# Weights centred later in the front, and SyncE's prologue copies in another order, in an audio tower on one core

**Profile.** One profiled execution on the slowest core, in us unless ns is written; L12 is line 12 of the kernel. 1 busy time (PEld: TensorE's weight loads), 2 busy tenths in 40 slices (PEclk: granted clock), 3 DMA queues, 4 the chain that ended last, 5 costly groups with the idle time before them and its releaser, 6 DMA issues. The chain is left out here.

```text
span 699.3 us, 15646 instructions
## 1 busy us (share of the span) xinstructions
PE 552.8 (79%) x5109; PEld 355.4 (51%) x5111; DVE 464.8 (66%) x970; ACT 455.0 (65%) x984; POOL 152.7 (22%) x159
## 2 busy tenths in 40 slices
PE   4405768999999999999999994639703868897996
PEld 2304334555566555656655542618602546665674
DVE  0697547876777877777787733675696677846354
ACT  1767755887877898887889773617632435664563
POOL 0403014353222333322233040311105002100000
PEclk9857979999999999999999996568955986889898
DMA  8000725344355443435544200000014211000000
GB/s 132 0 0 9 189 75 136 96 113 115 94 136 136 112 114 103 124 92 136 136 112 114 49 3 8 21 0 1 0 31 96 63 30 39 20 9 11 13 11 15
DMA packets 62934, 47.19 MB, mean 67 GB/s; under 512 B 28391, under 2 KB 56498, under 8 KB 62770
## 3 DMA queue, kind: packets, MB, share of 16 engines
q1 hardware_dynamic: 61642, 46.20, 27.0%
q10 hardware_dynamic: 1256, 0.53, 0.4%
HBM read 30.59 MB, written 15.72 MB: 66 GB/s over the span
## 5 line engine op out<-in xcount | busy, mean ns | idle before, releaser
L930 DVE TENSOR_REDUCE NM<-PS 128x2 f32<-128x510 f32 x256 | 169.3, 685 | 83.5 <-PE PS L707 81.8
L845 ACT ACTIVATE EX<-PS 128x512 f32<-128x512 f32 x256 | 148.2, 593 | 56.6 <-PE PS L716 54.4
L716 PE MATMUL PS<-QS,KS 99*128 99x256 bf16 x512 | 100.1, 279 | 6.8 <-DMA QS<-MT 5.8
L707 PE MATMUL PS<-KS,QS 96*128 96x255 bf16 x512 | 99.2, 276 | 4.1 <-DVE NM L930 2.8
L716 PEld LDWEIGHTS PS<-QS,KS 99*128 99x128 bf16 x512 | 38.4, 98 | 66.2 <-issue 40.5
L731 PE MATMUL PS<-EX,ones 128*32 128x256 f32 (+1 forms) x1024 | 69.5, 389 | 0.0
L731 PE MATMUL PS<-EX,V 128*32 128x256 f32 (+1 forms) x1024 | 68.7, 385 | 0.0
L707 PEld LDWEIGHTS PS<-KS,QS 96*128 96x128 bf16 x512 | 48.3, 99 | 16.8 <-DVE NM L930 8.3
L557 POOL TENSOR_TENSOR QR<-QR,QP 128x512 f32<-128x512 f32 x28 | 32.5, 1162 | 100.1 <-ACT QR L805 99.8
L1029 POOL TENSOR_TENSOR O<-AH 128x256 f32<-128x256 f32 x32 | 23.4, 731 | 141.6 <-DVE AH L951 141.6
L2089 DVE TENSOR_TENSOR WM<-PS,G 128x640 f32<-128x640 f32 x16 | 13.2, 823 | 39.5 <-PE PS L1782 39.5
(11 more groups left out here) (300 smaller groups left out, 1106.0 us busy)
## 6 DMA issues: line engine op xcount, KB each, us to landing
parts_scratch<-QP SPq DMA_DIRECT2D x32, 384.0 KB, 3.0
QS<-parts_scratch SPq DMA_DIRECT2D x32, 192.0 KB, 3.3
KS<-parts_scratch SPq DMA_DIRECT2D x32, 192.0 KB, 3.4
QS<-parts_scratch SPq DMA_DIRECT2D x32, 128.0 KB, 3.1
KS<-parts_scratch SPq DMA_DIRECT2D x32, 128.0 KB, 3.3
QS<-parts_scratch SPq DMA_DIRECT2D x32, 64.0 KB, 3.1
KS<-parts_scratch SPq DMA_DIRECT2D x32, 64.0 KB, 3.1
WF<-k SPq DMA_DIRECT2D x2, 657.0 KB, 6.9
```

The source lines that it names most:

```text
L707: mm = nc.tensor.matmul(PS[:, s % 2, NTP * j:NTP * j + NT], QS[t.p][0:STACK, s, TP * j:TP * j + TP], KS[t.p][0:STACK, s, 0:NT], start=True ...
L716: mm = nc.tensor.matmul(PS[:, 2 + s % 2, NTP * j:NTP * j + NTP], KS[t.p][:, ORDER[s], TP * j:TP * j + TP], QS[t.p][:, ORDER[s], :], start= ...
L845: nc.scalar.activation(EX[s // 4 % 2][:, s % 4].rearrange("p j t -> p (j t)"), PS[:, 2 + s % 2, :], ACT.Exp).then_inc(exps_ready, 1)
L930: nc.vector.tensor_reduce(NM[:, s, :], PS[:, s % 2, :].rearrange("p (j k) -> p j k", j=2)[:, :, 0:NT], AX.X, ALU.max, negate=True).then_in ...
```

**Starting point.**

| | before |
|---|---|
| median of 3 runs | 697.88 us (697.62 to 699.87) |
| the profiled execution: its own time, its span | 701.08 us, 699.3 us |
| busy share of the span: PE, DVE, ACT, POOL | 79%, 66%, 65%, 22% |
| PE busy from 0 to 64 us (front) | 21.2 us |
| PE busy from 80 to 95 us, from 95 to 112 us | 9.23 us, 14.59 us |
| PE busy from 150 to 300 us | 148.51 us, at a granted clock of 1.00 |

**Reference program.**

```python
interp  = cubic_interpolate_1d(signal, 0.25)
kw      = 0.5 * (windows + 1.3) ** 2 + 0.5 * exp(-0.5 * (windows - 0.7) ** 2)
M       = abs(fft(kw, axis=-1));  Mmax = max(M, axis=-1)
h       = soft_minimum(M * sigmoid(M - 0.12 * Mmax), 0.9 * Mmax)

q, k, v = x @ Wq, split(x @ Wkv)              # x = layernorm(h); 16 q/k heads of 16, 8 value heads of 32
attn    = softmax(q k^T / 4)                  # 255 x 255 for each of 16 heads
out     = (attn[even heads] - lam * attn[odd heads]) @ v
out     = (out - mean(out)) * rsqrt(var(out) + eps) * gamma + beta      # per value head
h       = h + (out * sigmoid(x @ Wg + bg)) @ Wout + bout
h       = h + mixture_of_experts(layernorm(h)); h = h + attention(layernorm(h)); h = h + experts(layernorm(h))
```

**Patch.** VectorE's two instructions that centre the value weights stand behind the second part's points instead of ahead of the first; ScalarE's rounding of the first 1024 weight columns, which needs them, stands behind the second part's exponential instead of ahead of the first part's squares. In SyncE's prologue the second signal's `park` stands between the two stack halves of the first signal, and the first signal's `max_rows` stands ahead of the last stack half of the second.

```diff
@@ scalar, front
-                act.wait_ge(values_centered, 1)
-                nc.scalar.copy(WS[:, 0, 0:NQKVG], WF[:, 0:NQKVG]).then_inc(weights_first, 1)
                 act.wait_ge(consts_made, 1)
                 for s, (n, u) in enumerate(((0, 0), (0, 1), (1, 0), (1, 1))):
                     act.wait_ge(points_ready, s + 1)
...
                     nc.scalar.activation(TG[part], TG[part], ACT.Exp, scale=-0.5).then_inc(terms_ready, 1)
+                    if s == 1:
+                        act.wait_ge(values_centered, 1)
+                        nc.scalar.copy(WS[:, 0, 0:NQKVG], WF[:, 0:NQKVG]).then_inc(weights_first, 1)
@@ vector, front
-                vec.wait_ge(weights_in, 32)
-                heads = WF[:, 2 * 256:3 * 256].rearrange("p (h v) -> p h v", v=VH)
-                chain.link(nc.vector.tensor_reduce(WM8[:], heads, AX.X, ALU.add))
-                nc.vector.scalar_tensor_tensor(out=heads, in0=WM8[:].unsqueeze(2).broadcast_to([128, 8, VH]), scalar=-1.0 / VH,
-                                               in1=heads, op0=ALU.mult, op1=ALU.add).then_inc(values_centered, 1)
-
                 vec.wait_ge(consts_in, 64)
...
                     nc.vector.tensor_tensor(TX[part], PS[:, value, :].rearrange("p (q t) -> p q t", q=4), TP2[part], ALU.add).then_inc(points_ready, 1)
+                    if s == 1:
+                        (the same wait and the same two instructions)
@@ sync, attention
                 def prologue():
-                    for c in range(2):
-                        park(Signal(0, c))
-                        for g in range(2):
-                            stack(Signal(0, c), g)
+                    park(Signal(0, 0))
+                    stack(Signal(0, 0), 0)
+                    park(Signal(0, 1))
+                    stack(Signal(0, 0), 1)
+                    stack(Signal(0, 1), 0)
                     max_rows(Signal(0, 0), 0)
+                    stack(Signal(0, 1), 1)
```

More of the change, by code:

```diff
@@ L423, in _ @@
                     nc.vector.tensor_tensor(TX[part], PS[:, value, :].rearrange("p (q t) -> p q t", q=4), TP2[part], ALU.add).then_inc(points_ready, 1)
+                    if s == 1:
+                        vec.wait_ge(weights_in, 32)
+                        heads = WF[:, 2 * 256:3 * 256].rearrange("p (h v) -> p h v", v=VH)
+                        chain.link(nc.vector.tensor_reduce(WM8[:], heads, AX.X, ALU.add))
+                        nc.vector.scalar_tensor_tensor(out=heads, in0=WM8[:].unsqueeze(2).broadcast_to([128, 8, VH]), scalar=-1.0 / VH,
+                                                       in1=heads, op0=ALU.mult, op1=ALU.add).then_inc(values_centered, 1)
                 for s, (n, u) in enumerate(((0, 0), (0, 1), (1, 0), (1, 1))):
```

**Forecast.** TensorE starves in serial stretches ahead of an attention loop where it is nearly always busy, so time won there should reach the end: 697.9 - 2.1 - 4.6 - 1.5 = 689.7 us, range 687.0 to 693.0.

**After the run.** Faster: a run takes 0.89% less time than it did.

| | before | after |
|---|---|---|
| median, runs on the same chips | 698.77 us (8 runs, 696.96 to 702.14) | 694.0 us (8 runs, 688.82 to 695.65) |
| ratio, 95% interval | | 0.9911 (0.9888 to 0.9934) |
| the profiled execution: time, span | 701.08 us, 699.3 us | 688.82 us, 687.0 us |

By the ratio the change takes 0.0089 x 698.77 = 6.2 us away (4.6 to 7.8); the two medians lie 4.8 us apart, near the lower end of that interval. The two profiled spans lie 12.3 us apart, which is not the effect: the profiled execution before is above its median, and the one after is the shortest of its eight. So traces are compared here by stages, and totals by medians.

What follows compares the result with a forecast made beforehand.

Steps and rivals of the forecast that it cites:

- 2.1 in the front: Front: VectorE's 3.2 us lost at the weights' DMA, less ScalarE's 1.05 us rounding, ends chain and transform 2.1 us sooner.
- 4.6 from the wait: Prologue: maxima rows sent at 87.7 us, not 92.88, spare TensorE 5.1 us; 4.6 taken because VectorE gains less.
- 1.5 from the clock: After the prologue's idle stretch TensorE ran 95 to 112 us at mean clock 0.80; without the gap, 1.5 us credited.
- main step: Prologue: rows of maxima sent when ready at 87.7 us land near 90.2; 4.6 us saved.
- VectorE's later readiness: Prologue: VectorE, busy with maxima until about 92 us, gains a little less than TensorE's 5.1 us; 4.6 taken.
- The rival: Prologue: parked transfer delays scores, rows queue anyway, last half-stack late; loses 4 us against front's gain, 700 us; slower 0.03.
- that chain: Front: ScalarE's chain, with its 1.05 us rounding now between parts 1 and 2; to end about 2.1 us sooner.

**Why the prediction held in its direction and gave too much.**

The main cause of the measured 6.2 us (4.6 to 7.8) is the order of SyncE's list. The first rows of maxima were ready at 87.7 us, but in the list they stood behind the second signal's two half-stacks, and these behind a 3.7 us wait for that signal's parked transfer to land (81.24 to 84.93):

```profile
80.70 0.54 SPq L595 DMA_DIRECT2D parts_scratch<-QP  x1
84.93 1.80 SPq L615 DMA_DIRECT2D QS<-parts_scratch  x3
```

The rows went out at 92.88, and TensorE, ScalarE and VectorE waited. With the new order alone, and the old front, the kernel took 694.24 us, 6.0 us less than before (4.0 to 8.1), and the first transposed scores came 21.7 us behind SyncE's first parking (its first write to the scratch tensor) instead of 26.9. With the front's edit alone it took 698.86 us, 1.3 us less (0 to 2.7).

The forecast was 8.2 us: 2.1 in the front, 4.6 from the wait, 1.5 from the clock. It was 689.7 us, range 687.0 to 693.0, from 697.9 us before; the ratio puts the changed kernel at 691.7 us on that base, inside the range, while the measured median, 694.0 us, stands beside a median of 698.77. Its main step, that rows sent when they are ready save 4.6 us, held; the traces give 5.2, and VectorE's later readiness, for which half a microsecond had been taken off, cost nothing that shows. The rival, that the parked transfer holds up the first signal's second half, that the rows queue behind the stacks, and that the kernel loses, did not happen: the second half's scores began 16.9 us behind the first parking before (68.52 to 85.47) and after (67.16 to 84.10), and from the rows' issue to the transposed scores it took 2.5 us in both.

Two steps promised more than the traces gave.

- "So that chain should end 3.2 - 1.05, about 2.1 us sooner, and the transform with it." The chain on ScalarE did end sooner: its last exponential ended at 26.7 us before and at 25.4 after, and by these times would have ended about 2.1 sooner had the first interpolated pair not been done at 15.1 instead of 14.3 in that run. But the transform does not hang on ScalarE alone: it ended 0.9 us sooner (31.7 and 30.7), and with the front's edit alone the kernel took 1.3 us less (0 to 2.7, which does not exclude 2.1). VectorE's sums stand between, with both inputs in SBUF. The rounding, moved back, now releases GpSimd's subtraction of the weights exactly when the sums begin (21.68 and 21.67 us). Before, that subtraction ran from 18.74 to 20.88 beside VectorE's reads of PSUM, which kept their 0.69 us, and only GpSimd's later instructions met the first two sums. The four sums took 7.19 us as a group instead of 4.62, and the last ended 1.4 us later than before. With GpSimd held back until the sums are done, each takes 0.69 us, and the kernel takes 690.66 us, 8.9 less than before and 2.7 less than the change gives by the ratios (0.9911 - 0.9873 of 699 us). These two ratios come from different runs and their intervals meet, but the sums' durations are not in doubt. The Trainium skill, "SBUF — State Buffer", section "SBUF: two separate sides", has the rule: VectorE with two SBUF inputs and a GpSimd instruction that reads SBUF exclude each other for the whole of an instruction. The trace agrees: a sum is 0.69 us alone and up to 2.61 beside GpSimd.

- "Without the gap I credit 1.5 us" for TensorE's clock. That the clock fell in the gap and stayed low behind it is shown: TensorE stopped at 90.3 us, and the granted clock was 0.50 (1.2 of 2.4 GHz) from 92 to 101 us before, and 1.00 in that stretch when 22 matmuls filled the gap of the kernel before. But taking the gap away does not keep it up in every run: with SyncE's new order alone the mean from 95 to 101 us was 0.89, and lower stretches came at 93 to 96 and near 108 us. From the transposed scores to the first split of the second signal's maxima it took 11.1 us before, 10.5 with the new order alone (0.6 less) and 9.2 in the changed kernel's trace, its fastest run (1.9 less). With the front's edit alone, where the gap stayed, it took 10.2, so two traces of the old order differ by 0.9 us in this stretch. With the gap filled by matmuls ten runs gave 0.9 us less, with zero inside the interval. So the size of this term is not settled: these runs cannot tell 0.6 from 1.5.

With the terms as measured, 1.3 for the front, 5.2 for the wait and 0.6 for the clock (the trace of the new order alone), the sum is 7.1 us; the two halves of the change alone, 1.3 and 6.0, make 7.3. Both lie inside the interval, the forecast's 8.2 above it. The 12.3 us between the two profiled spans mislead: from the last transposed scores to the end, where nothing was changed, it takes 280.4 us in the trace before, 279.6 with SyncE's new order alone, 280.2 with the front's edit alone, and 277.3 in the changed kernel's.

**What to carry to other kernels.**

An engine that only issues transfers is a queue in program order: sort its list by when each item is ready and who starves without it, and put waits for a landing where other issues can fill them. When an instruction is moved, follow what it releases: here a rounding moved by 3 us put GpSimd's subtraction beside VectorE's additions in SBUF, and the front won 1.3 us, where the kernel with GpSimd held back points to about 4. Judge small effects by medians of many runs and by differences between two milestones of the same trace, not by two profiled spans.

**What the runs showed of the hardware that was not expected.**

GpSimd pays too when the two engines meet: its first subtraction took 2.65 us beside the sums, 2.12 when held back until they were done. When it was held back, VectorE's next instructions with both inputs in SBUF met it instead: a product of 16 columns took 2.10 us where it took 0.17 before, and an addition 2.59 where it took 0.68. ScalarE still came to what it makes of these additions at 31.58 us, and in the changed kernel at 34.10.

```profile
25.83 2.10 DVE L433 TENSOR_TENSOR LV<-LV 128x16 f32<-128x16 f32 x1
```

The place where TensorE's clock falls is not fixed: between 84 and 132 us it fell in two stretches in the traces before and with SyncE's new order alone, in one with the whole change, and in none with the gap ahead of the transposed scores filled with matmuls.
